# VectorE and GpSimd order in an fp8 attention stage: the softmax reciprocal moved, the scaling of z split into eight with a fused clip

**Trace summary.** How to read it: one execution, slowest core, us unless ns; L and a number is a source line. 1 busy time by engine, 2 the same in 40 slices (tenths; PEclk the granted TensorE clock), 3 DMA queues, 4 the chain that set the end, 5 groups by cost and what they waited for, 6 DMA issues and landing times. The chain is left out here.

```text
span 2209.1 us, 41200 instructions
## 1 busy us (share of the span) xinstructions
PE 1896.8 (86%) x12949; PEld 1179.8 (53%) x12949; DVE 1709.0 (77%) x3966; ACT 1376.2 (62%) x3527; POOL 989.9 (45%) x1285
## 2 busy tenths in 40 slices
PE   5999889899769999999999997597678676888888
PEld 3444355666436776777777776364344243333335
DVE  4899869465579999999999976664785776888845
ACT  0677732344159998999899996132366565677743
POOL 4444200444366666666665542533873444334210
PEclk7899979999889999999999998798699788899979
DMA  6577530678330000010000004422996312677510
GB/s 152 135 173 180 150 109 1 195 244 264 100 62 19 25 23 18 23 25 20 20 18 18 6 1 135 171 87 72 245 266 174 94 35 52 145 194 187 138 36 39
DMA packets 258373, 223.66 MB, mean 101 GB/s; under 512 B 36607, under 2 KB 237970, under 8 KB 257906
## 3 DMA queue, kind: packets, MB, share of 16 engines
q1 hardware_dynamic: 234866, 179.26, 29.8%
q0 software_dynamic: 12240, 32.39, 5.8%
q10 hardware_dynamic: 11056, 9.38, 1.3%
HBM read 142.50 MB, written 79.32 MB: 100 GB/s over the span
## 5 line engine op out<-in xcount | busy, mean ns | idle before, releaser
L3610 POOL TENSOR_TENSOR f_hr<-f_hr,half_pow 128x4 f32<-128x4 f32 x192 | 209.6, 1092 | 252.7 <-DVE f_hr L3430 251.5
L966 ACT ACTIVATE a_PT<-bank 128x512 f32<-128x512 f32 x384 | 213.8, 603 | 89.2 <-PE bank L720 79.4
L852 DVE TENSOR_REDUCE a_nm<-bank 128x2 f32<-128x512 f32 x384 | 242.8, 682 | 26.9 <-PE bank L713 22.8
L713 PE MATMUL bank<-a_stack_k,a_stack_q 57*128 57x256 bf16 (+1 forms) x768 | 164.6, 298 | 83.6 <-DVE a_nm L852 46.8
L3305 PE MATMUL bank<-f_cut_w,f_zc 128*128 128x512 f16 x768 | 200.5, 385 | 14.3 <-DVE f_raw L3440 8.9
L3523 ACT ACTIVATE f_Pm<-bank,f_nmax 128x128 f32<-128x128 f32 x512 | 183.4, 387 | 22.1 <-DVE f_nmax L3445 21.5
L966 ACT ACTIVATE f_cut_w<-bank 128x512 f32<-128x512 f32 x256 | 141.4, 600 | 46.9 <-PE bank L720 36.3
L852 DVE TENSOR_REDUCE spare<-bank 128x2 f32<-128x512 f32 x256 | 162.3, 680 | 8.5 <-PE bank L713 7.0
L720 PE MATMUL bank<-a_stack_q,a_stack_k 60*128 60x256 bf16 (+1 forms) x768 | 158.3, 291 | 4.3 <-ACT a_PT L966 4.1
L3535 ACT ACTIVATE f_cb<-bank,f_rsmooth 128x128 bf16<-128x128 f32 x512 | 148.9, 389 | 18.8 <-PE bank L3265 16.7
L3558 ACT ACTIVATE f_sq<-bank 128x512 f32<-128x512 f32 x192 | 117.7, 613 | 62.0 <-PE bank L3305 33.9
(11 more groups left out here) (419 smaller groups left out, 4913.9 us busy)
## 6 DMA issues: line engine op xcount, KB each, us to landing
o<-a_sums SPq DMA_DIRECT2D x32, 512.0 KB
cut<-a_parts SPq DMA_DIRECT2D x64, 192.0 KB
cut<-a_parts SPq DMA_DIRECT2D x96, 128.0 KB
m_w<-in_w SPq DMA_DIRECT2D x32, 368.0 KB
moe_out<-m_oe ACTq DMA_DIRECT2D x32, 256.0 KB
cut<-spare SPq DMA_DIRECT2D x32, 192.0 KB, 3.5
cut<-spare SPq DMA_DIRECT2D x48, 128.0 KB, 2.6
spare<-cut SPq DMA_DIRECT2D x32, 192.0 KB, 3.8
```

Source lines behind the costliest of these rows:

```text
L713: x = t.matmul(ps[:, n * D:(n + 1) * D], self.stack_q[rows, i, slot, n * P:(n + 1) * P], self.stack_k[rows, i, slot, :], start=True, stop= ...
L852: v.tensor_reduce(self.nm[:, g % 2, :, at % self.J, at // self.J], self.k.bank[h % 3][:, :].rearrange("p (n m) -> p n m", n=2), AX.X, ALU. ...
L966: a.activation(self.PT[:, h % 8, :, :].rearrange("p m n -> p (m n)"), self.k.bank[3 + h % 3][:, :], ACT.Exp).then_inc(self.a_exp.sem, 1)
L3610: g.tensor_tensor(f, f, self.k.half_pow[:, 0:self.HPB], ALU.pow).then_inc(self.g_hr.sem, 1)
```

**Timings so far.**

- median of 3 runs: 2210.84 us
- the profiled execution's own time: 2210.84 us
- its span in the profile: 2209.1 us
- granted TensorE clock, mean of the span: 0.916 of full speed
- first and last clip `round_c` (L3455) in the stage: 663.4 us and 1351.1 us
- PE, DVE, ACT, POOL busy, whole span: 86%, 77%, 62%, 45%
- POOL waits for the sums of squares (L3610 for L3430), 800 to 1300 us: 184.2 us

**Reference program.**

```python
def _div_clamp_fp8(x, scale):
    y = jnp.clip(x.astype(jnp.float32) / scale, -FP8_MAX, FP8_MAX)
    y = y.astype(jnp.bfloat16).astype(jnp.float32)
    return _fp8_roundtrip(y)

ln_out = _ln(hidden_states, ln_w, ln_b)
q = _ln(_fp8_linear_pertensor(ln_out, wq, wq_scale, q_in_scale).reshape(b, s, g, hpg, d), qln_w, qln_b)
k = _ln(_fp8_linear_pertensor(ln_out, wk, wk_scale, k_in_scale).reshape(b, s, g, d), kln_w, kln_b)
v = _fp8_linear_pertensor(ln_out, wv, wv_scale, v_in_scale).reshape(b, s, g, d)
core = _gqa(q, k, v).reshape(b, s, nh * d)
qx = ...   # as q; kx and vx come from the context without fp8
xout = _gqa(qx, kx, vx).reshape(b, s, nh * d)
catq = _div_clamp_fp8(jnp.concatenate([core, xout], axis=-1), proj_smooth)
return jnp.einsum('bsi,oi->bso', catq, wproj) * (proj_in_scale * proj_w_scale)
```

**Modification.** In the VectorE step, the reciprocal of the softmax sums (`sums`) moves from the front of the step to a place behind the third rounding operation, the first rounding operation moves up to just behind the maxima, the output's addition goes in front of the late sums of squares, and the second rounding operation in front of both. GpSimd's step is put in the same order: late head factors, division, early head factors, and the gathers last. The scaling of z by the inverse input scales, one `tensor_tensor` over 4 x 2 x 128 elements, becomes eight `tensor_scalar` of 128 elements, each with its own scale per partition and with the upper clip as second operation; the clip of z behind it keeps only the lower bound.

```diff
         for w in self.steps():
             u = w - self.PRE
             rounding = self.round_c(v, u - 5) if self.on(u - 5) else iter(())
-            late = [x for x in self.late(w - 1) if self.kind(x) == "N"]
-            if self.on(u - 2):
-                self.sums(v, u - 2)
             if self.on(u - 1):
                 self.maxima(v, u - 1)
+            next(rounding, None)
             for x in self.early(w - 1):
                 self.scale_heads(v, x)
             next(rounding, None)
-            for x in late:
-                self.head_squares(v, x)
             for x in self.made.get(w - 1, []):
                 if x[1] == "o":
                     self.add(v, x)
+            late = [x for x in self.late(w - 1) if self.kind(x) == "N"]
+            for x in late:
+                self.head_squares(v, x)
             next(rounding, None)
-            next(rounding, None)
+            if self.on(u - 2):
+                self.sums(v, u - 2)
             self.prepare(v, w)
             for x in self.early(w):
                 self.head_squares(v, x)
@@ scale_z
-        at = c.mark(v.tensor_tensor(self.zc[:, b % 2], self.zT[:, :, :].unsqueeze(1).to_broadcast([P, 4, DC, P]),
-                                    self.fp8.rins[:, :, :].unsqueeze(3).to_broadcast([P, 4, DC, P]), ALU.mult))
+        for j in range(4):
+            for c_ in range(DC):
+                at = c.mark(v.tensor_scalar(self.zc[:, b % 2, j, c_, :], self.zT[:, c_, :], self.fp8.rins[:, j, c_:c_ + 1], FP8_MAX,
+                                            ALU.mult, ALU.min))
         self.z_scaled = at
@@ clip_z
-        c.mark(v.tensor_scalar(zb, zb, FP8_MAX, -FP8_MAX, ALU.min, ALU.max))
+        c.mark(v.tensor_scalar(zb, zb, -FP8_MAX, None, ALU.max))
@@ pool
         for w in self.steps():
             u = w - self.PRE
-            if self.on(u - 2):
-                self.divide(g, u - 2)
             for x in self.late(w - 1):
                 if self.kind(x) == "N":
                     self.head_factors(g, x)
+            if self.on(u - 2):
+                self.divide(g, u - 2)
+            for x in self.early(w):
+                self.head_factors(g, x)
             for j in range(TOP_K):
                 b = self.batch(w, self.GATHERED[j])
                 if b is not None:
                     self.combine.gather(g, self.rows, b, j)
-            for x in self.early(w):
-                self.head_factors(g, x)
```

**Forecast.** TensorE was taken to bound the attention stage; VectorE would gain some 18 us, of which TensorE could use at most 15 and 9 was taken: 2210.8 - 9 = 2202 us, range 2194 to 2212.

**Outcome.** Slower: a run takes 0.72% more time than it did.

The changed kernel takes 2224.44 us (median of 10 runs, 2216.5 to 2237.68) against 2210.28 us before (median of 10 runs): a ratio of the means of 1.0072, 95% interval 1.0048 to 1.0095. It is slower by 0.7%, where 2202 us was forecast. One further execution took 4529.87 us and is left out.

The account below looks back on a forecast made before the run.

Parts of the forecast that it names:

- TensorE bounds the stage, so a faster VectorE gains at most TensorE's idle time, about 15 us: Attention stage: TensorE busy 489.45 of 500 us; only its idle time, 10.5 us per 500, 15 over the stage, is returnable.
- The clip is held up by the division and the change gives that back: Clip in `round_c`, 464 ns on average against 280 at best: VectorE gets back up to 128 x 184 ns = 24 us.
- The division moves away from the clip and meets nothing that matters: With the reciprocal after the third rounding operation, GpSimd's division starts later, away from the clip; no new hold-up was priced.
- some 18 us less had been forecast: VectorE over the stage: up to 24 us back from the clip, 6 us more for scaling z, some 18 us gained.
- Eight scalings of z in place of one take 1.5 to 1.7 us, 6 us more in all: Scaling of z on VectorE: one 1207 ns operation becomes eight of 1.5 to 1.7 us in all, 16 x 0.4 = 6 us more.
- The strongest way to the other side: Later division meets operations on z, later late sums delay head scaling: 0.05 us over 128 steps, about 2217 us; slower 0.13.

**Why the prediction was wrong.**

The stage is the attention with fp8 rounding, from the first to the last clip of `round_c`, 128 steps in 16 batches; z is the normalised input that each batch scales and rounds before its projections.

**The main cause.** The change moved GpSimd's division of the softmax (128 x 512, 1.03 us, once a step) away from one VectorE operation and onto others, where it holds VectorE up for longer in all; and in the steady part of the stage VectorE had only about 5% of room (busy 475.64 of 500 us before, 490.45 after). Over the stage VectorE's busy time rose by 34.0 us, 15.0 us of which fitted into its idle time and 19.0 us of which lengthened the stage. The evidence is one pair of runs. With the division replaced by a GpSimd operation as long that touches four elements per partition, the new order and the old took 2189.9 and 2190.0 us, with stages of 671.8 and 670.9 us, where with the division they are 706.7 and 687.7 us. So the division's interference costs the old order 17 us and the new one 35 us, and of the 19.0 us by which the stage grew 0.9 us is left without it. TensorE is busy without a gap in both runs and would hide a small cost of the new order, but VectorE's busy time shows that there is little to hide: without the division the new order has 2 us more of it over the stage, with the division 34 us.

**TensorE bounds the stage, so a faster VectorE gains at most TensorE's idle time, about 15 us: right as a reading, of no use to the forecast.** With the division's traffic gone the stage of the old order falls to 671 us with TensorE busy 500 of 500 us in its steady part, 17 us below before, near the 15 us that the idle time gave. But VectorE did not get faster. TensorE was busy 98% of the time because VectorE at 95% just kept up, and that leaves little before the roles swap.

**The clip is held up by the division and the change gives that back: right.** It went from 464 to 280 ns on average in the steady part, and over the stage its 128 executions went from 57.6 to 35.9 us in all; with the division replaced in the old order it took 283 ns.

**The division moves away from the clip and meets nothing that matters: this step failed.** What the division would meet in its new place stood at nothing in the forecast sum. The reciprocal now stands right in front of the preparation of z, the early sum of squares and the first fp8 sum, and the division starts with it. VectorE's instructions in the stage changed as follows:

| VectorE operation | before, ns each | after, ns each | over the stage, us |
|---|---|---|---|
| first fp8 sum (two bf16 tensors) | 415 | 656 | 52.8 to 78.8: +26.0 |
| scaling of z (one, then eight) | 1207 | 2400 | 16.9 to 33.7: +16.8 |
| sum of z (two bf16 tensors) | 693 | 1411 | 9.7 to 19.8: +10.1 |
| last shift of z (two fp32 tensors) | 485 | 1145 | 6.3 to 14.9: +8.6 |
| second fp8 sum (held up in the last steps alone) | 420 | 416 | 53.4 to 59.5: +6.1 |
| exponent mask | 280 | 355 | 35.6 to 44.3: +8.7 |
| clip | 464 | 280 | 57.6 to 35.9: -21.7 |
| third rounding operation | 368 | 277 | 45.6 to 35.5: -10.1 |

The means are those of 800 to 1300 us. With the small changes of all other groups it comes to +43 us, and to 34.0 us once time in which two instructions overlap is counted once, where some 18 us less had been forecast. The changes of the exponent mask and of the third rounding operation are not the division's doing: without the division the mask still takes 353 ns in the new order. They go with the gather, a GpSimd instruction too, which the change moved to the end of GpSimd's step. Before, the third operation took 0.52 us on average in the 36 steps in which a gather lay beside it and 0.29 us in the others; after, the mask took 0.52 us in 37 steps beside a gather and 0.28 us in the others. No run took the gather away, so this part is read from the traces and not shown by a run; it nearly cancels (+8.7 and -10.1 us).

In the trace before, only fast `tensor_scalar` operations were long, and the prediction named only fast operations as what the division holds up. The sums were undisturbed there because the division never lay beside them. The division holds up VectorE operations with two tensors in SBUF as well, a bf16 sum (0.41 to 1.20 us) and an fp32 shift (0.49 to 1.15 us). The reduction of squares, with one tensor in, runs through it in its usual 0.68 us. The Trainium skill has this in its page "SBUF — State Buffer" (section "SBUF: two separate sides"): VectorE and GpSimd share a pair of ports under an exclusive lock, which a VectorE instruction takes in a 2-port mode or, against a GpSimd operation that reads SBUF, with two SBUF inputs. The trace agrees for the division, with 656 ns against 416 ns without it.

**Eight scalings of z in place of one take 1.5 to 1.7 us, 6 us more in all: right as a price, wrong in this order.** Put alone into the kernel before, they take 1.64 us and the time is the same (2208.0 us, ratio 0.9999). In the new order they take 2.40 us. There the split costs much more than its price: with the order changed and z scaled by one instruction, the kernel took 2212.5 us (ratio 1.0016, interval 0.9997 to 1.0034) and the stage 695.4 us; the eight add 11.3 us to the stage. The single instruction starts 0.17 us ahead of the division and keeps the division waiting (1.92 us in place of 1.03). Between eight short ones the division gets in and the rest wait. With the eight moved ahead of the reciprocal, so that the division can't start before they are done, they took 1.65 us, but the first fp8 sum became longer in turn (716 ns) and the stage stayed at 702.8 us. So about 4 of the 11.3 us are shown to hang on whether the eight stand behind the reciprocal or ahead of it; the other 7.4 us go with there being eight at all in a VectorE that is busy 98% of the time. Their longer sum, 16 x 0.46 us (1.65 against 1.19) = 7 us, is the size of it, but how it divides between that and the longer stalls was not separated.

**The strongest way to the other side**, at 2217 us, had the later division meeting the operations on z, and that half was the mechanism, though the largest single loss, the first fp8 sum, was not in it. Its other half, the late sums of squares and GpSimd's powers holding up the head scaling, was not the mechanism: after the change VectorE's head scaling waits for GpSimd only 2.0 us between 660 and 1385 us. Its 0.05 us a step was not worked out from a row. The division's 1.03 us beside the list of what stands behind the reciprocal gives an estimate: with 0.3 us between the division's start and theirs, some 0.7 us could be lost in three of the eight steps of a batch (shift, scaling and sum of z), 34 us over 16 batches, more than the clip's 22 us.

**What to carry to other kernels.**

When VectorE and GpSimd hold each other up, moving one operation only chooses which others it meets: list what will run in the microsecond behind its new start, and price each as disturbed, before counting what the old place gives back. A two-tensor operation that was never disturbed in a trace may simply never have had the neighbour. Splitting a long VectorE instruction into short ones gives GpSimd places to get in: here the split cost 11.3 us of the stage with the division beside it and VectorE nearly full, and 0.7 us without the division beside it.

**What the runs showed of the hardware.**

- Of the division and a VectorE operation that it holds up, the one that started first ran on. The scaling of z in one instruction (1.19 us) started 0.17 us ahead of the division and ran at its normal length, and the division took 1.92 us in place of 1.03; a sum that started inside a division took 1.20 us in place of 0.41.
- How long a GpSimd instruction lasts doesn't tell whether it holds VectorE up. The power of four elements per partition takes as long as the division (1071 against 1035 ns), but fast and two-tensor VectorE operations run through it at full speed. In the kernel before, 93 second fp8 sums lie wholly inside such a power and take 412 to 427 ns, and 58 third rounding operations take 293 to 295 ns; the sum at 1006.42 takes 0.42 us inside the power of 1006.15 to 1007.28.

```profile
1006.15 1.13 POOL L3610 TENSOR_TENSOR f_hr<-f_hr,half_pow 128x4 f32<-128x4 f32 x1 [2.36 <-DVE f_hr L3430]
```
```profile
1006.42 0.42 DVE L3467 TENSOR_TENSOR f_cb<-f_cs,f_cm 128x512 bf16<-128x512 bf16 x1
```

- The Trainium skill's page "SBUF — State Buffer" (section "Terms") has the lock on the ports that VectorE and GpSimd share held for the full instruction. For the division the traces agree: the sum that started 0.12 us into it ended 0.28 us behind its end. For the power on four elements they do not, as far as the profile's span of a GpSimd instruction tells, and the measurement decides here.
